# A conditioned attention block on eight cores: one first load for five small tensors, attention values weighed by quarters, and three steps moved

## The chip, the cores and the metric

The kernel runs on the 8 cores of one Trainium2 chip. Each core works on its own 4 of 32 batches and never talks to the others. The metric is the device time in microseconds of the slowest core.

## What is computed

The reference, cut to what matters (every linear layer has its bias, and the heads are 16 of 8 features each; 128 tokens of 128 features per batch):

```python
x = rmsnorm(tokens, attn_norm_w)
scale, shift = jnp.split(modulation @ film_w.T + film_b, 2, axis=-1)
x = x * (1.0 + 0.1 * jnp.tanh(scale))[:, None, :] + shift[:, None, :]
q, k, v = jnp.split(x @ qkv_w.T + qkv_b, 3, axis=-1)          # split into heads, rope on q and k
tokens = tokens + merge_heads(masked_attn(q, k, v, valid)) @ out_w.T + out_b
query, src = rmsnorm(tokens, sq_norm_w), rmsnorm(seq_tokens, s_norm_w)
attended = merge_heads(masked_attn(cq, ck, cv, svalid)) @ mha_out_w.T + mha_out_b   # cross attention
update = attended * valid_rows
gate = jax.nn.sigmoid(jnp.concatenate([tokens, update], axis=-1) @ gate_w.T + gate_b)
tokens = tokens + gate * update
g, val = jnp.split(rmsnorm(tokens, ffn_norm_w) @ gu_w.T + gu_b, 2, axis=-1)
return tokens + jax.nn.silu(g) * val @ down_w.T + down_b
```

## The kernel before

The program is written engine by engine, with semaphores between the engines; each engine does its work in the order in which it is written. There is no scheduler.

**Units.** A unit is one attention of one batch: units 0 to 3 are the self attention of the four batches, 4 to 7 the cross attention. The 16 heads of a unit go in four quarters of 4 heads. For each quarter TensorE makes the scores twice: once with queries on the partitions ("a", L319), from which VectorE takes the row maxima (`maxima`, L862, tile `top`), and once with keys on the partitions ("b", L325), with the maxima added (L311), from which ScalarE takes the exponentials (`exps`, L697, tile `probs`). TensorE then multiplies by the values (`weigh`, L349, into `ps_o`), and VectorE divides by the row sums (`divide`, L870 to L880: `turned`, `inverse`, `quotient`, `att`).

**Bursts.** `burst(k)` interleaves two quarters of "a" of one unit with two quarters of "b" of the unit before. Between the bursts TensorE does the rest. After an odd burst come `turn_tops` (L334, the maxima turned), `weigh` in two halves of 8 heads, each behind its exponentials, between the halves the turned root of the second norm (`turn_root`, L376), and last the cross query (`dense`, L267), which needs VectorE's `norm2` (L892). After an even burst comes the output product (`out_product`, L361) and one further product. In an odd burst the mean square of a batch (`mean_square`, L370) stands in the middle. The small products take turns in the PSUM banks G0 and G1: `take` picks the one that was used longest ago.

**The start.** SyncE loads `x_in` of the first two batches, then the film weights into `we`, then the identity `eye`; ScalarE's queue loads `col` (28 columns of biases, norm weights and selectors) and then `mask_u`, one row of 512 bytes per partition that is read 128 times. TensorE turns `x_n` with `eye` (`turn`, L247), ScalarE scales it by the film values into `xm` (L671), and 16 products (`rotated`, L256) make rotated and unrotated queries and keys of batches 0 and 1. Warm-up products on zeros (`warm_up`, L232) stand between these steps. On GpSimd stand `pick` (L617, a copy of a column of `col`), the root of the first norm (`root`, L545), and later the sum of the rope halves (`add_turned`, L579).

## Time and profile before

| | |
|---|---|
| median of 2 runs | 88.04 us (87.92 to 88.15) |
| profiled execution | 87.95 us; the span of its slowest core (core 1) is 86.2 us, 1.75 us less |
| spans of the other cores | 84.7 to 85.8 us |
| busy shares of core 1 | PE 90%, PE weight load 69%, VectorE 61%, ScalarE 52%, GpSimd 33% |
| out of HBM | 2.80 MB at 36 GB/s over the span |

The span runs from the first to the last instruction of a core; 1.75 us of the time lie outside of it. A busy PE is a pipeline with something in it, so its 90% do not say that the work fills it.

### The profile page before, as it was taken

What the parts mean: (1) busy time and instruction counts of PE and PEld (TensorE: products, weight loads), DVE (VectorE), ACT (ScalarE), POOL (GpSimd) and SP (SyncE); (2) the same over time, 40 slices, a digit from 0 to 9 for tenths busy, and PEclk for the clock granted to TensorE, in tenths of its full rate; (3) what the DMA queues carried; (4) which work ended last, traced back from release to release, by engine and by line L of the source; (5) the groups of instructions that cost most, each with busy time, mean ns of one, the idle gap of its engine ahead of it and who ended that gap; (6) DMA issues with size and microseconds to landing.
All of it is one profiled execution on the core that took longest, in us unless ns stands there. A gap on an engine that the chain in (4) does not pass through costs nothing.

```text
span 86.2 us, 2711 instructions; the slowest of 8 cores (84.7 to 86.2 us)
## 1 busy us (share of the span) xinstructions
PE 77.5 (90%) x1111; PEld 59.6 (69%) x1111; DVE 52.5 (61%) x132; ACT 45.1 (52%) x116; POOL 28.7 (33%) x63
## 2 busy tenths in 40 slices
PE   3937999799989999999999999798999999999970
PEld 1315795588967658858667667666786779889950
DVE  4514268999577478478777577677701667648340
ACT  2801908747698773773572572773628825521200
POOL 7940052666800226525525624604201200340000
PEclk9999999999999999999999999999999999999998
DMA  0765598700000000000000000000000000100111
GB/s 18 137 129 152 87 341 195 239 4 8 4 8 0 4 8 0 0 8 0 0 0 8 4 0 8 0 0 8 0 0 0 8 0 0 30 0 8 30 30 30
DMA packets 2484, 3.24 MB, mean 38 GB/s; under 512 B 412, under 2 KB 1820, under 8 KB 2472
## 3 DMA queue, kind: packets, MB, share of 16 engines
q1 hardware_dynamic: 2184, 2.99, 13.3%
q10 hardware_dynamic: 288, 0.08, 1.0%
q8 instruction: 9, 0.15, 0.7%
q14 instruction: 3, 0.02, 0.1%
HBM read 2.80 MB, written 0.26 MB: 36 GB/s over the span
## 4 chain that ended last, share of the span: by engine, by line
PE 69%; ACT 12%; DMA 7%; issue 5%; DVE 4%; SPq 1%; DVEq 0%
PE ps_a L319 10%; ACT probs L697 8%; DMA eye<-tables 7%; PE ps_o L349 7%; PE ps_g L256 6%; PE ps_b L325 5%; PE ps_g L399 4%; PE ps_g L319 4%; PE ps_g L267 4%; PE ps_g L413 3%; PE ps_a L301 3%; PE ps_b L232 2%; PE ps_b L399 2%; PE ps_g L262 2%; PE ps_b L311 2%
## 5 line engine op out<-in xcount | busy, mean ns | idle before, releaser
L697 ACT ACTIVATE probs<-ps_b 128x512 f32<-128x512 f32 x30 | 16.7, 595 | 12.3 <-PE ps_b L325 12.3
L325 PE MATMUL ps_b<-by_head,keys 32*128 32x128 f32 x240 | 17.7, 274 | 0.0
L862 DVE TENSOR_REDUCE top<-ps_a 128x4 f32<-128x512 f32 x21 | 13.9, 684 | 5.9 <-PE ps_a L319 3.2
L319 PE MATMUL ps_a<-keys,by_head 32*128 32x128 f32 x168 | 17.0, 275 | 0.0
L325 PEld LDWEIGHTS ps_b<-by_head,keys 32*128 32x128 f32 x240 | 16.2, 186 | 0.0
L319 PEld LDWEIGHTS ps_a<-keys,by_head 32*128 32x128 f32 x168 | 15.7, 186 | 0.2
L349 PE MATMUL ps_o<-probs,v_pad 128*32 128x128 f32 x256 | 10.3, 279 | 0.7 <-ACT probs L697 0.2
L541 POOL TENSOR_TENSOR rt<-ms,minus_half 128x1 f32<-128x1 f32 x8 | 4.4, 551 | 18.4 <-ACT ms L708 18.4
L319 PE MATMUL ps_g<-keys,by_head 32*128 32x128 f32 x72 | 10.1, 274 | 0.0
L319 PEld LDWEIGHTS ps_g<-keys,by_head 32*128 32x128 f32 x72 | 9.3, 186 | 0.1
L349 PEld LDWEIGHTS ps_o<-probs,v_pad 128*32 128x32 f32 x256 | 6.0, 109 | 2.9 <-ACT probs L697 1.8
L591 POOL TENSOR_TENSOR by_head<-cross_q,col 128x512 f32<-128x512 f32 x4 | 4.5, 1128 | 10.0 <-ACT cross_q L690 10.0
L862 DVE TENSOR_REDUCE top<-ps_g 128x4 f32<-128x512 f32 x9 | 6.2, 686 | 2.4 <-PE ps_a L319 2.4
L311 PE MATMUL ps_b<-top_t,ones_mask 32*128 32x512 bf16 x30 | 7.2, 385 | 0.4
L232 PE MATMUL ps_b<-warm 128*128 128x512 bf16 x13 | 6.1, 628 | 1.3 <-POOL warm L609 1.3
L256 PE MATMUL ps_g<-xm,we 128*128 128x128 f32 x32 | 5.9, 353 | 0.6 <-ACT xm L671 0.6
L256 PEld LDWEIGHTS ps_g<-xm,we 128*128 128x128 f32 x32 | 5.6, 261 | 1.3 <-issue 1.2
L870 DVE STREAM_TRANSPOSE turned<-ps_o 128x256 f32<-128x256 f32 x8 | 3.6, 450 | 4.4 <-PE ps_o L349 4.4
L301 PE MATMUL ps_a<-ones_mask,pick 32*128 32x512 bf16 x21 | 6.1, 384 | 0.0
L703 ACT ACTIVATE top_t<-ps_g 128x512 bf16<-128x512 bf16 x8 | 4.8, 602 | 1.1 <-PE ps_g L334 1.1
L605 POOL CAST top_part<-top 128x16 bf16<-128x16 f32 x8 | 2.0, 254 | 9.2 <-DVE top L862 8.8
L545 POOL TENSOR_TENSOR rt<-ms,minus_half 128x2 f32<-128x2 f32 (+1 forms) x3 | 2.4, 813 | 6.5 <-ACT ms L741 5.5
(174 smaller groups left out, 161.8 us busy)
## 6 DMA issues: line engine op xcount, KB each, us to landing
wl<-w_late SPq DMA_DIRECT2D x1, 960.0 KB, 6.5
x_in<-x_tok SPq DMA_DIRECT2D x2, 128.0 KB, 2.7
we<-w_early SPq DMA_DIRECT2D x1, 256.0 KB, 5.4
s_in<-side_tok SPq DMA_DIRECT2D x1, 256.0 KB, 2.8
wm<-w_mid SPq DMA_DIRECT2D x1, 256.0 KB, 3.1
x_t<-x_feat SPq DMA_DIRECT2D x1, 256.0 KB, 3.4
out<-result SPq DMA_DIRECT2D x4, 64.0 KB, 1.6
we<-w_early SPq DMA_DIRECT2D x1, 128.0 KB, 5.0
```

The source lines that it names most:

```text
L232: pe.matmul(ps_b[k % 2][:, :], warm[:, 0:128], warm[:, :], start=True, stop=True)
L256: mm = pe.matmul(to[:, of(i)], we[:, w, :], xm[:, of(b)], start=True, stop=True)
L301: pe.matmul(bank_of_a(n, j)[:, :].rearrange("q (h k) -> q h k", h=HT), pick[rows, :], ones_mask[rows, of(b)].unsqueeze(1).to_broadcast([QU ...
L311: pe.matmul(bank_of_b(n, j)[:, :], ones_mask[rows, of(b)], top_t[rows, n % 2, :], start=True, stop=False)
L319: mm = pe.matmul(bank_of_a(n, j)[:, of(h)], by_head[ph][rows, b, h, :], keys[ph][rows, of(b)], start=False, stop=h == HT - 1)
L325: mm = pe.matmul(bank_of_b(n, j)[:, of(h)], keys[ph][rows, of(b)], by_head[ph][rows, b, h, :], start=False, stop=h == HT - 1)
L349: mm = pe.matmul(ps_o[32 * c:32 * c + 32, u * 256:(u + 1) * 256].rearrange("p (b r q) -> p r b q", r=2, q=32)[:, r], v_pad[ph][:, b, at:at ...
L399: mm = pe.matmul(to[:, of(j)], wl[:, at + j, :], norm3[:, of(b)], start=False, stop=j == CH - 1)
L591: pool.tensor_tensor(by_head[CROSS][:, b, :, :], cross_q[:, of(b)].unsqueeze(1).to_broadcast([D, HT, S]), col[:, C_HEAD:C_HEAD + HT].unsqu ...
L697: act.activation(probs[:, n % 2, j * HT * S:(j + 1) * HT * S], bank_of_b(n, j)[:, :], ACT.Exp, scale=SCALE).then_inc(exp_done, 1)
L703: act.activation(top_t[:, n % 2, :], src[:, :].bitcast(BF16)[:, 0:HT * S], ACT.Copy).then_inc(taken_sem(("top", n)), 1)
L862: dve.tensor_reduce(top[:, n, HT * j:HT * (j + 1)], bank_of_a(n, j)[:, :].rearrange("p (h k) -> p h k", h=HT), AX.X, ALU.max, negate=True) ...
```

## The change

1. **One first load.** Film weights, `eye` and `col` become one tensor `first` of 412 columns (206 KB), one transfer on SyncE's queue behind `x_in`. Everything that waited for one of the three waits for `first_s`: TensorE's film products, VectorE's film values, and GpSimd's `pick`, which stands ahead of the root. ScalarE's queue now begins with `mask_u`.
2. **Warm-ups.** 6, 1, 2 and 3 products instead of 8, 3 and 2; the one is new and stands between the film products and the transposes of `x_n`.
3. **Weighing by quarters.** `weigh` waits for the exponentials of each quarter by itself. For units 1 to 4 the first quarter is done already after the even burst, behind the output product and the further product. The order of the heads in `ps_o` and in the weight matrices changes with it, and so does the layout of the ones in `v_pad`.
4. **Late mean square.** L370 stands one group of heads later in the odd burst, and the cross query goes into the bank of the turned root.
5. **GpSimd.** `mask_cross(b)` waits until VectorE's quotient of unit b + 1 is written, and the first `add_turned` stands ahead of the root of the second pair of batches.

```diff
@@ film, on TensorE
-                pe.wait_ge(wf_s, 16)
-                pe.wait_ge(col_s, 16)
+                pe.wait_ge(first_s, 16)
@@ burst
-                    if h == 2 and squares_of is not None:
+                    if h == HT - 1 and squares_of is not None:
@@ weigh
-            def weigh(n, r):
+            def weigh(n, first, last=None):
-                if r == 0:
-                    taken(pe, "v" if ph == SELF else "cv")
-                    wait(pe, o_taken, n)
-                pe.wait_ge(exp_done, NQ * n + 2 * (r + 1))
-                for j in range(2):
-                    for c in range(4):
-                        h = 8 * r + 2 * c + j
+                for i in range(first, (first if last is None else last) + 1):
+                    if i == 0:
+                        taken(pe, "v" if ph == SELF else "cv")
+                        wait(pe, o_taken, n)
+                    pe.wait_ge(exp_done, NQ * n + i + 1)
+                    r, j = divmod(i, 2)
+                    for c in range(HT):
+                        h = HT * i + c
@@ TensorE's order
             warm_up(WARM_0)
             film()
-            pe.wait_ge(eye_s, 16)
+            warm_up(WARM_1)
...
-                        weigh(n + 1, 0)
+                        weigh(n + 1, 0 if n < 0 else 1, 1)
                     if 0 <= n < NB:
                         turn_root(("r2", n), 2, n)
                     if n >= -1:
-                        weigh(n + 1, 1)
+                        weigh(n + 1, 2, 3)
...
-                        dense(("cq", n), wm[:, W_CQ, :], norm2[:, of(n)])
+                        dense(("cq", n), wm[:, W_CQ, :], norm2[:, of(n)], 1, held_at[("r2", n)][0])
...
+                if n >= 0:
+                    weigh(n + 1, 0)
@@ SyncE
-            sp.dma_start(we[:, W_FILM:W_Q, :], w_early[:, W_FILM:W_Q, :]).then_inc(wf_s, 16)
-            sp.dma_start(eye[:, :], tables[:, I_EYE, :]).then_inc(eye_s, 16)
+            sp.dma_start(first[:, :], firsts).then_inc(first_s, 16)
@@ GpSimd
             def mask_cross(b):
+                pool.wait_ge(quotient_set, b + 2)
                 taken(pool, ("cq", b))
...
-            pool.wait_ge(col_s, 16)
+            pool.wait_ge(first_s, 16)
             pool.tensor_copy(pick[:, :], col[:, C_PICK:C_PICK + 1].to_broadcast([128, 128])).then_inc(pick_set, 1)
...
             pool.wait_ge(pads_set, 5)
+            add_turned(0, (1,))
             pool.wait_ge(mean_set[0], PAIRS)
             root(0, slice(PB, NB))
             pool.wait_ge(root_set[0], PAIRS)
-            add_turned(0, (1,))
@@ ScalarE
-            act.dma_start(col[:, :], cols).then_inc(col_s, 16)
             act.dma_start(mask_u8[:, :], mask.to_broadcast([128, T])).then_inc(mask_s, 16)
```

GpSimd at the start, before: `pick` waits for the small load of the columns, and the root of the second pair stands ahead of the sum of the keys.

```order
L617 CAST pick<-col 128x128 [waits cols_loaded]
L545 ISA
L545 TENSOR_TENSOR rt<-ms,minus_half 128x2 [waits mean0_set,consts_set]
L626 MEMSET v_pad 128x32 [waits cross_pad_cleared,pads_set,root0_set]
...
L545 TENSOR_TENSOR rt<-ms,minus_half 128x2 [waits mean0_set,pads_set]
L579 TENSOR_TENSOR keys<-keys,sined_k 128x128 [waits bank2_emptied,root0_set]
```

The same place now:

```order
L623 CAST pick<-first 128x128 [waits first_loaded]
L548 ISA
L548 TENSOR_TENSOR rt<-ms,minus_half 128x2 [waits mean0_set,consts_set]
L632 MEMSET v_pad 128x8x4 [waits cross_pad_cleared,pads_set,root0_set]
...
L582 TENSOR_TENSOR keys<-keys,sined_k 128x128 [waits bank2_emptied,pads_set]
L548 TENSOR_TENSOR rt<-ms,minus_half 128x2 [waits mean0_set]
```

The wait of `pick` has become the wait for the bundle, and the second root has moved behind the sum of the keys.

TensorE from the output product of batch 2 into the ninth burst, before (`ps_b<-top_t` opens the "b" scores, `ps_a` and `ps_g<-ones_mask` the "a" scores):

```order
L361 MATMUL ps_g<-att,wm 128x128 [waits att_set,bank1_emptied]
L366 MATMUL ps_g<-col,wl 128x1 [waits bank0_emptied,late_loaded]
L301 MATMUL ps_g<-ones_mask,pick 128x512 [waits max_done,cross_heads_masked,bank0_emptied]
L301 MATMUL ps_a<-ones_mask,pick 128x512 [waits max_done]
L311 MATMUL ps_b<-top_t,ones_mask 128x512 [waits exp_done] x2
```

The same place now:

```order
L363 MATMUL ps_g<-att,wm 128x128 [waits att_set,bank1_emptied]
L368 MATMUL ps_g<-first,wl 128x1 [waits bank0_emptied,late_loaded]
L351 MATMUL ps_o<-probs,v_pad 32x4x32 [waits exp_done,o_taken,bank1_emptied]
L351 MATMUL ps_o<-probs,v_pad 32x4x32 x3
L301 MATMUL ps_g<-ones_mask,pick 128x512 [waits max_done,cross_heads_masked,bank0_emptied]
L301 MATMUL ps_a<-ones_mask,pick 128x512 [waits max_done]
L311 MATMUL ps_b<-top_t,ones_mask 128x512 [waits exp_done] x2
```

A quarter of `weigh` has moved in between the further product and the opening of the burst.

TensorE after the ninth burst, before:

```order
L334 MATMUL ps_g<-eye_b,top_part 128x128 x3
L349 MATMUL ps_o<-probs,v_pad 32x4x32 [waits exp_done,o_taken,bank1_emptied]
L349 MATMUL ps_o<-probs,v_pad 32x4x32 x7
L376 MATMUL ps_g<-eye,rt 128x128 [waits root2_set,bank1_emptied]
L349 MATMUL ps_o<-probs,v_pad 32x4x32 [waits exp_done]
L349 MATMUL ps_o<-probs,v_pad 32x4x32 x7
L267 MATMUL ps_g<-norm,wm 128x128 [waits bank0_emptied,bank1_emptied]
```

The same place now:

```order
L334 MATMUL ps_g<-eye_b,top_part 128x128 x3
L351 MATMUL ps_o<-probs,v_pad 32x4x32 [waits exp_done]
L351 MATMUL ps_o<-probs,v_pad 32x4x32 x3
L378 MATMUL ps_g<-first,rt 128x128 [waits root2_set,bank1_emptied]
L351 MATMUL ps_o<-probs,v_pad 32x4x32 [waits exp_done]
L351 MATMUL ps_o<-probs,v_pad 32x4x32 x3
L351 MATMUL ps_o<-probs,v_pad 32x4x32 [waits exp_done]
L351 MATMUL ps_o<-probs,v_pad 32x4x32 x3
L267 MATMUL ps_g<-norm,wm 128x128 [waits bank1_emptied]
```

Twelve of the sixteen matmuls are left here, behind three waits, and the cross query waits for one bank instead of two.

## Rows read from the trace of the kernel before

**Rows 1.** The page: span, and the chain's shares by engine.

```profile
span 86.2 us, 2711 instructions; the slowest of 8 cores (84.7 to 86.2 us)
...
PE 69%; ACT 12%; DMA 7%; issue 5%; DVE 4%; SPq 1%; DVEq 0%
```

**Rows 2.** Chain of waits, core 1, the start: start us, us, what.

```profile
1.65 6.12 DMA eye<-tables
...
7.82 0.69 PE ps_g L247 x2
8.50 1.28 PE ps_b L232 x3
9.78 3.41 PE ps_g L256 x16
13.20 0.80 PE ps_b L232 x2
...
15.21 0.38 PE ps_g L247 x2
...
18.92 1.05 PE ps_g L256 x8
```

**Rows 3.** Timeline, core 1, DMA issues: start us, us, queue, line, what.

```profile
0.74 0.40 ACTq L660 DMA_DIRECT2D col<-cols  x1
1.17 0.45 ACTq L661 DMA_DIRECT2D mask_u<-mask  x1
1.18 0.42 SPq L515 DMA_DIRECT2D we<-w_early  x1
```

**Rows 4.** DMA issues, core 1: KB each, us from issue to landing.

```profile
we<-w_early SPq DMA_DIRECT2D x1, 128.0 KB, 5.0
...
mask_u<-mask ACTq DMA_DIRECT2D x1, 64.0 KB, 6.4
```

**Rows 5.** Timeline, core 1, GpSimd, VectorE and ScalarE at the start.

```profile
3.79 0.29 POOL L617 CAST pick<-col 128x128 bf16<-128x128 f32 x1
4.20 0.72 POOL L545 TENSOR_TENSOR rt<-ms,minus_half 128x2 f32<-128x2 f32 x1
4.95 0.42 DVE L935 TENSOR_TENSOR x_n<-x_in,rt 128x256 f32<-128x256 f32 x1 [1.46 <-POOL rt L545]
...
8.62 0.81 ACT L671 ACTIVATE xm<-ps_g,film 128x128 f32<-128x128 f32 x2 [1.07 <-PE ps_g L247]
```

**Rows 6.** Windows of core 0: ..., granted clock third from the end.

```profile
10.00:11.00 1.00, 1.00 (x7) 1.00 (x7) 0.00 (x0) 0.62 (x4) 0.20 (x1) 0.50 0.35 135
```

**Rows 7.** Timeline, core 1, TensorE: the second half of `weigh` for unit 0.

```profile
24.86 0.64 PE L349 MATMUL ps_o<-probs,v_pad 128*32 128x128 f32 x16 [0.24 <-ACT probs L697]
```

**Rows 8.** Chain of waits, core 1, around the seventh and ninth bursts and unit 5.

```profile
35.22 0.32 PE ps_a L301
...
40.61 1.07 ACT probs L697 x2
41.73 0.37 PE ps_b L311
...
42.56 0.31 PE ps_g L370 x2
...
44.77 0.65 PE ps_o L349 x16
45.42 0.42 PE ps_g L267 x2
...
57.88 0.69 PE ps_o L349 x16
```

**Rows 9.** Timeline, core 1: VectorE's norm2, its quotient, and GpSimd's cross heads.

```profile
33.09 0.29 DVE L875 TENSOR_TENSOR quotient<-turned,inverse 128x128 f32<-128x128 f32 x1
33.15 1.13 POOL L591 TENSOR_TENSOR by_head<-cross_q,col 128x512 f32<-128x512 f32 x1 [2.50 <-ACT cross_q L690]
...
44.76 0.34 DVE L892 SCALAR_TENSOR_TENSOR norm<-t,col,ps_g 128x128 f32<-128x128 f32 x1
```

More of the change, by code:

```diff
@@ L54 @@
 N_C = C_CVB + 1
[L55 to L56 removed]
+N_FIRST = F_COL + N_C
+WARM_0, WARM_1, WARM_2, WARM_3 = 6, 1, 2, 3
 GU_G, GU_VAL, GU_ONES, N_GU = 0, D, 2 * D, 2 * D + CH * S
@@ L65, in wait, with build @@
         eng.wait_ge(sem, value)
-def build(nc, x_tok, x_feat, side_tok, mask, tables, cols, w_early, w_mid, w_late, gu_rows, out):
+def build(nc, x_tok, x_feat, side_tok, mask, tables, firsts, w_early, w_mid, w_late, gu_rows, out):
     with ExitStack() as ctx:
@@ L83, in build @@
         mask_u8 = sb("mask_u8", [128, T], U8)
-        eye = sb("eye", [128, 128])
+        first = sb("first", [D, N_FIRST])
+        film_w, eye, col = first[:, F_FILM:F_EYE], first[:, F_EYE:F_COL], first[:, F_COL:]
         turns = sb("turns", [D, 2, S])
-        col = sb("col", [D, N_C])
         we, wm, wl = sb("we", [D, N_EARLY, D]), sb("wm", [D, N_MID, D]), sb("wl", [D, N_LATE, D])
@@ L134, in build @@
         x_in_s = [sem(f"x{p}_loaded") for p in range(PAIRS)]
-        s_in_s, x_t_s, mask_s, eye_s, turns_s, col_s, wf_s, we_s, wv_s, wm_s, wl_s, gu_s = (sem(n) for n in (
-            "side_loaded", "x_feat_loaded", "mask_loaded", "eye_loaded", "turns_loaded", "cols_loaded", "film_loaded",
+        s_in_s, x_t_s, mask_s, first_s, turns_s, we_s, wv_s, wm_s, wl_s, gu_s = (sem(n) for n in (
+            "side_loaded", "x_feat_loaded", "mask_loaded", "first_loaded", "turns_loaded",
             "early_loaded", "values_loaded", "mid_loaded", "late_loaded", "gu_rows_loaded"))
@@ L624, in _ @@
             for ph in range(2):
-                heads = v_pad[ph][:, :, :].rearrange("t b (n c) -> t (b n) c", c=52)
-                pool.memset(heads[:, :, 16:17], 1.0).then_inc(pads_set, 1)
-                pool.memset(heads[:, :, 35:36], 1.0).then_inc(pads_set, 1)
+                heads = v_pad[ph][:, :, :].rearrange("t b (r j c w) -> t (b r) j c w", j=2, c=HT, w=26)
+                pool.memset(heads[:, :, 0, :, 16:17], 1.0).then_inc(pads_set, 1)
+                pool.memset(heads[:, :, 1, :, 9:10], 1.0).then_inc(pads_set, 1)
             pool.wait_ge(pads_set, 5)
+            add_turned(0, (1,))
             pool.wait_ge(mean_set[0], PAIRS)
@@ L659, in _ @@
         def _(act):
-            act.dma_start(col[:, :], cols).then_inc(col_s, 16)
-            act.dma_start(mask_u8[:, :], mask.to_broadcast([128, T])).then_inc(mask_s, 16)
             def square(n, src, b):
@@ L742, in mean_of_x @@
                                ).then_inc(mean_set[0], 1)
+            act.dma_start(mask_u8[:, :], mask.to_broadcast([128, T])).then_inc(mask_s, 16)
             act.wait_ge(x_in_s[0], 16)
@@ L1054 @@
     down_w = list(given["down_w"].reshape(D, CH, D).transpose(1, 0, 2))
-    kept = np.arange(D).reshape(2, 4, 2, HD).transpose(1, 0, 2, 3).reshape(-1)
+    kept = np.arange(D).reshape(2, 2, 4, HD).transpose(2, 0, 1, 3).reshape(-1)
     shared = {
         "tables": position_tables(),
-        "w_early": turned(*film_w, qkv_w[0], qkv_w[0][swapped], qkv_w[1], qkv_w[1][swapped], qkv_w[2]),
+        "w_early": turned(qkv_w[0], qkv_w[0][swapped], qkv_w[1], qkv_w[1][swapped], qkv_w[2]),
         "w_mid": turned(given["out_w"][:, kept], *in_w),
@@ L1080 @@
             "mask": np.ascontiguousarray(given["mask_BxS_bk0"][own].reshape(1, T)),
-            "cols": np.ascontiguousarray(np.concatenate(
-                [np.stack(columns, axis=1), given["cond_1024"][own].T, picks.astype(np.float32),
+            "firsts": np.ascontiguousarray(np.concatenate(
+                [*(w.T for w in film_w), np.eye(D, dtype=np.float32), np.stack(columns, axis=1), given["cond_1024"][own].T, picks.astype(np.float32),
                  np.stack([qkv_b[2][kept], in_b[2][kept]], axis=1)], axis=1)),
@@ L1088 @@
                            kind="ExternalInput").ap()
-            for name in ("x_tok", "x_feat", "side_tok", "mask", "tables", "cols", "w_early", "w_mid", "w_late",
+            for name in ("x_tok", "x_feat", "side_tok", "mask", "tables", "firsts", "w_early", "w_mid", "w_late",
                          "gu_rows")]
```

35 lines of the change are left out of this document (17 added, 18 removed).

## The prediction

> **What bounds the kernel now.** I read the page first: TensorE holds 69% of the chain that ended last, ScalarE 12%, and one group of a load 7% [rows 1]. So the kernel is a chain of TensorE's own work, broken at a few places where it waits. The chain of waits in order of time shows those places, and the change touches two of them.
>
> The first is the start [rows 2]. From 1.65 to 7.77 us the chain is one small transfer, the identity. Then TensorE turns x_n (7.82), runs three warm-ups (1.28 us), and starts the 16 projections at 9.78. They take 3.41 us, which is half speed: on core 0 the granted clock reads 0.50 in this stretch, the lower of the two levels of 1.2 and 2.4 GHz [rows 6], and 8 such products later take 1.05, so 16 would take 2.10 at the higher one [rows 2]. (Core 1's record says nothing before its first change of clock, but the same 16 products last as long there.)
>
> The second is the stretch from the fourth to the eleventh burst. There the chain changes over to ScalarE's exponentials wherever TensorE has nothing to do but wait for them: once ahead of the second half of the weighing of unit 0 (idle 0.24, then 0.64 of work) [rows 7], and twice around the ninth burst, ahead of it (40.61 to 41.73) and behind it (the second half starts at 44.77 and the cross query follows at 45.42) [rows 8].
>
> **The first load.** What it removes: one transfer of SyncE's queue and one of ScalarE's. What it moves: the mask's transfer to the head of ScalarE's queue, from 1.17 to the place of the columns at 0.74 [rows 3], 0.43 earlier. What it adds: 142 KB in front of everything that needed the identity or a column.
>
> When does the bundle land? Film weights landed at 1.18 + 5.0 = 6.2, the mask at 1.17 + 6.4 = 7.6, the identity at 7.77 [rows 2 to 4]. The order of the issues alone explains it: the film's transfer was issued together with the mask, the identity half a microsecond behind it, and the identity landed 0.2 after the mask though it has half the film's bytes. 64 KB in 6.4 us is also far slower than the film's 128 KB in 5.0, so the mask is what holds the others up. In the changed kernel the bundle is issued at 1.18 and the mask at 0.74: the bundle takes the identity's place, behind the mask. Mask: 7.57 - 0.43 = 7.14. Bundle behind it: the identity needed 0.2 for 64 KB, so 206 KB need about 0.6: 7.7. As the film's 128 KB no longer stand ahead of the mask, up to 0.4 may come off: I take 7.55. Bounds: 6.2 (it keeps the film's place) and 8.2 (the mask isn't faster at all).
>
> The Trainium skill (DMA: Bandwidth & Descriptors, Queues, rings and completion order) says that each DMA engine goes round the queues that have work for it and takes a whole packet of several descriptors from one before it turns to the next. By that rule the order at an engine was x_in, columns, film, mask, identity, and becomes x_in, mask, bundle: it speaks against this change. The trace agrees: film 6.2, mask 7.6, identity 7.8.
>
> Who waits for it? Not only TensorE. On GpSimd `pick` waits for the bundle, and behind `pick` stands the root, for which VectorE waits to make x_n. Before, `pick` ran at 3.79, the root at 4.20, x_n from 4.95 to 5.37, all long before the identity [rows 5]. These 1.58 us were under cover of the load; now they follow it. With 0.1 for two semaphores, the transposes start at 7.55 + 1.68 = 9.23 instead of 7.82: **+1.41**. The film's products and values run beside this piece, as long as they did, so they end with it and don't add.
>
> Warm-ups: between transposes and projections stand two instead of three. At 7.82 + 1.25 the first slice of xm is ready (8.62 + half of 0.81 and a little), and three warm-ups held the projections until 9.78; one fewer is a third of 1.28: **-0.43**, if the clock is low there again. Behind the projections stand three instead of two, 0.80 for two: the first burst then waited for the last of them at 14.00 [rows 2]. A third costs 0 (clock up by then, other waits hide it) to 0.4: **+0.2**. The two that are missing from the first group cost nothing by themselves, since TensorE waits for the load behind them.
>
> GpSimd's sum ahead of the second root: that root now comes after VectorE's rope of batch 0, and the second pair's x_n a little later. Its transposes stand behind a whole burst, at 15.21 [rows 2]; I take 0, with up to 0.2 if VectorE's row of work there becomes late.
>
> Start: 1.41 - 0.43 + 0.2 = **+1.2**.
>
> **Weighing by quarters.** Eight matmuls of a half take 0.64, so a quarter takes 0.3 [rows 7].
> - Unit 0: only the last quarter is left behind the last exponential: -0.3, since the transposes of the side features behind it wait for nothing late.
> - Units 3 and 4 (ninth and eleventh burst): the first quarter goes into the wait of 40.61 to 41.73. The first exponential is ready in its middle, so 0.3 of work fits, and the burst opens when it did. Behind the burst the query would come 0.3 earlier, at 45.1; its other input, VectorE's norm2, ends at 44.76 + 0.34 = 45.10 [rows 8, 9] and is seen a little later, so the gain is cut to about 0.23. Twice: -0.46.
> - Units 1 and 2: ahead of the seventh burst TensorE is not waiting; a product of the values runs up to 35.2 and the burst follows at once [rows 8]. There the moved quarter costs its 0.3 and gives back the same 0.23: +0.07, twice, +0.14.
> - Unit 5: the second half starts at 57.88 behind the exponential [rows 8]; its first quarter can now go ahead, right after the mean square in front of it: between 0 and -0.3, and I take -0.16, as that product uses part of the gap.
>
> Late mean square: L370 (0.31) [rows 8] waits for a square that ScalarE makes during the burst; in the ninth and eleventh burst it comes later than its place, so moving it by one group of heads can give 0 to 0.3 each. I take 0.1, -0.2 in all. Its reader's chain (ScalarE, GpSimd's root, the turned root) gets later by as much as L370 does; its end, the turned root, stands behind the turned maxima and a quarter, and I take no cost for it. The query in the bank of the turned root drops the wait for ScalarE's `top_t`; without that the quarters' gain would be eaten there, so it is part of the sum above.
>
> Middle: -0.3 - 0.46 + 0.14 - 0.16 - 0.2 = **-1.0**. Bounds: -0.3 (only unit 0, if VectorE or ScalarE is next in line everywhere) and -1.4 (each of five units gives its full quarter).
>
> **GpSimd's cross heads** wait for VectorE's quotient. Before, they started at 33.15 while the quotient ran from 33.09 for 0.29 [rows 9]; the wait moves them by 0.3. Queued behind it on GpSimd are the split of the feed-forward bias and `split_tops`; TensorE wants their results only behind the next burst. 0, between -0.1 and +0.2.
>
> **Sum.** 87.95 + 1.2 - 1.0 = 88.15, say 88.2. The profiled run was 0.1 under the median of 88.04; the difference is inside the forecast's grain.
>
> **Rivals.**
> - *The bundle keeps the film's place* and lands at 6.2. The transposes then start at 6.2 + 1.68 = 7.9, as before; the start gives -0.2, the whole 87.95 - 0.2 - 1.0 = 86.8. For it: the film's landing, and one transfer fewer. Against it: the mask moves ahead. The Trainium skill (DMA: Bandwidth & Descriptors, Bandwidth) says that transfers under 64 KB are dominated by their descriptors, which favours one large load; no row here shows a gain from it. Chance 0.2.
> - *The clock.* TensorE's first stretch is shorter by two warm-ups and its wait longer, up to 9.2. If the clock still stands at the lower level when the first bursts run, these take twice as long: the first burst fills 14.00 to 15.21, and eight projections behind it take 1.05 [rows 2]; these 2.2 us of work would cost as much again, and I take 1.6 of it. 88.15 + 1.6 = 89.8, slower. It decides if the clock rises more than 1.2 us later than it did. For it: the long wait at the start; against it: it rose during the projections, and they shift as a whole. Chance 0.15.
> - *The quarters give nothing*: VectorE's norm2 and the first exponential are as late as TensorE. Middle -0.3, time 88.9. For it: norm2 ends 0.3 ahead of the query. Against it: unit 0, where no such input exists. Chance 0.2.
>
> **How the numbers follow.** The forecast has the chance 0.45. The range reaches from the first rival (86.8) to the last bounds of the start with the clock (89.8): 86.7 to 89.8, with about 0.1 left out on each side. A measurement of this kernel tells 2% from no change, 1.76 us: faster means under 86.3, which needs the first rival and the middle's full bound (0.06); slower means over 89.8, half of the clock's case and a late landing with little from the quarters (0.12); the rest, 0.82, is no change.
>
> **What would show it.** In the changed kernel's chain: the bundle from 1.2 to about 7.5; then GpSimd's `pick` and root and VectorE's x_n on the chain, which they were not; transposes at 9.2. From there to the ninth burst the lead must shrink: no idle time ahead of unit 0's last quarters beyond 0.3, the ninth burst opening as long behind the eighth as before, and the cross query about 0.2 after norm2's old distance. I am wrong if the bundle lands ahead of the mask, if x_n is not behind it, or if the time from the tenth burst to the end changes by more than 0.4, where I see only unit 5.

## The result and the profile after

The kernel before takes 88.19 us (median of 42 executions), the changed one 88.66 (43). The ratio is 1.0057, with a 95% interval of 1.0041 to 1.0073: 0.5 us slower, which counts as no change at 2%. The forecast was 88.2. The time falls inside its class and range, but between the likeliest case (88.2) and the third rival (88.9), nearer to the rival, and as the experiments show, two of its terms missed by 0.6 and 0.9 us in opposite directions. Every ratio in this document is of fast executions only: those in the slower state that some runs fall into are left out of it (five of seven of the kernel that issues the mask late, at most one of any other), while the medians given beside the ratios count all.

The profiled execution of the changed kernel took 88.93 us. Its page, for core 3:

```profile
span 87.2 us, 2709 instructions; the slowest of 8 cores (85.3 to 87.2 us)
PE 76%; DMA 7%; ACT 6%; DVE 4%; issue 3%; POOL 1%; POOLq 0%; DVEq 0%; ACTq 0%
...
L597 POOL TENSOR_TENSOR by_head<-cross_q,first 128x512 f32<-128x512 f32 x4 | 4.2, 1039 | 9.5 <-DVE quotient L880 9.5
```

Beside [rows 1]: ScalarE's share of the chain fell from 12% to 6%, as the quarters were meant to do, and TensorE's rose from 69% to 76% by about as much. These shares look as if a wait was exchanged for work; the lengths of the stages below show where.

The chain of waits of the same core at the start, in order of time:

```profile
0.74 5.84 DMA x_in<-x_tok
...
6.61 0.70 ACT junk L668 x4
...
7.40 0.30 ACT ms L745
...
7.87 0.70 POOL rt L548
...
8.59 0.43 DVE x_n L940
...
9.07 0.69 PE ps_g L247 x2
9.76 0.85 PE ps_b L233 x2
10.62 3.62 PE ps_g L256 x16
14.24 0.89 PE ps_b L233 x3
15.12 0.32 PE ps_a L301 x2
```

GpSimd's root and VectorE's x_n stand on the chain, which they did not in [rows 2]. But what they wait for on this core is not the bundle. It is x itself, whose transfer the change does not touch: issued at 0.74 as before, it is in at 6.58. In the kernel before, ScalarE's first square of x on core 1 could start at 2.97:

```profile
2.97 0.31 ACT L664 ACTIVATE junk<-x_in 128x128 bf16<-128x128 f32 x1
```

On core 0 of the changed kernel it is the bundle that gates (timeline; in brackets the idle time before and what ended it):

```profile
6.88 0.29 POOL L623 CAST pick<-first 128x128 bf16<-128x128 f32 x1 [3.02 <-DMA first<-firsts]
7.21 0.72 POOL L548 TENSOR_TENSOR rt<-ms,minus_half 128x2 f32<-128x2 f32 x1
...
7.97 0.43 DVE L940 TENSOR_TENSOR x_n<-x_in,rt 128x256 f32<-128x256 f32 x1 [4.47 <-POOL rt L548]
...
8.45 0.69 PE L247 MATMUL ps_g<-first,x_n 128*128 128x128 f32 x2
```

This is the step that the forecast described: `pick`, root, x_n and transposes one behind the other, 1.57 us from `pick` to the transposes. The same stretch on core 0 of the kernel before, for its lengths:

```profile
8.00 0.44 PE L247 MATMUL ps_g<-eye,x_n 128*128 128x128 f32 x2 [1.12 <-DMA eye<-tables]
8.27 0.81 PE L232 MATMUL ps_b<-warm 128*128 128x512 bf16 x3
9.16 3.55 PE L256 MATMUL ps_g<-xm,we 128*128 128x128 f32 x16
```

The transposes and warm-ups here ran mostly at the higher level of the clock: from 8.00 to 9.20 the granted clock of this core reads 0.90, and on core 3 of the changed kernel, whose transposes take 0.69, it reads 0.50.

Over the eight cores, ScalarE's first square of x starts at 5.59 (median; before 3.01), the transposes run at 8.26 (7.70), the projections at 9.67 (9.00), the first burst at 14.15 (13.35).

The single core misleads in the middle, too: core 3 of one run and core 1 of the other differ at the start by what loads happened to do. From the first burst on, however, the eight cores of a run agree to 0.02 us in the length of every stage (but for unit 0 on one core of the last column), so that lengths can be compared across runs. I took, on each core, the starts of the rows that bound a stage, and of the eight differences the median. A unit runs from one cross query (L267 out of norm2) to the next; unit 1 begins at the transposes of the side features. The first gate product is the one out of `upd` (L386). "Middle alone" and the columns behind it are experiments below.

| stage, us | before | changed | middle alone | no early quarter | quarter inside | late mean square | short maximum |
|---|---|---|---|---|---|---|---|
| first burst to side transposes (unit 0) | 11.50 | 11.28 | 11.28 | 11.28 | 11.28 | 11.50 | 11.28 |
| unit 1 | 6.74 | 6.96 | 6.96 | 6.63 | 6.64 | 6.75 | 6.85 |
| unit 2 | 6.60 | 6.79 | 6.79 | 6.45 | 6.45 | 6.60 | 6.74 |
| unit 3 | 6.57 | 6.43 | 6.43 | 6.43 | 6.64 | 6.57 | 6.35 |
| unit 4 | 6.57 | 6.43 | 6.44 | 6.43 | 6.63 | 6.57 | 6.36 |
| to the first gate product | 2.81 | 2.79 | 2.79 | 2.79 | 2.79 | 2.81 | 2.82 |
| from there to the last result | 29.18 | 29.14 | 29.13 | 29.13 | 29.14 | 29.18 | 29.13 |
| in unit 3: product of outputs to turned maxima | 3.00 | 3.05 | 3.05 | 3.01 | 3.21 | 2.99 | 3.00 |
| in unit 3: turned maxima to cross query | 1.89 | 1.77 | 1.77 | 1.77 | 1.78 | 1.89 | 1.66 |
| in unit 2: product of outputs to turned maxima | 3.03 | 3.41 | 3.41 | 3.03 | 3.03 | 3.02 | 3.38 |

Before to changed: -0.22 in unit 0, +0.22 and +0.19 in units 1 and 2, -0.14 in each of units 3 and 4, -0.06 behind them. The whole middle gives 0.15, where the forecast had 1.0. In unit 3 that is +0.05 ahead of the turned maxima, -0.12 from there to the query, and -0.07 between the query and the next product of the outputs; for the last piece no run shows a cause.

### The profile page after: what moved, and what is told of

It reads as the page before. It is cut to its first block, busy times and chain, and to the rows that moved or that the text cites. A ratio compares the mean times of both kernels' runs of the same rounds, so it can differ in the third digit from the quotient of the medians.

```text
span 87.2 us, 2709 instructions; the slowest of 8 cores (85.3 to 87.2 us)
## 1 busy us (share of the span) xinstructions
PE 76.2 (87%) x1110; PEld 58.0 (67%) x1110; DVE 52.6 (60%) x132; ACT 45.3 (52%) x116; POOL 28.5 (33%) x63
## 4 chain that ended last, share of the span: by engine, by line
PE 76%; DMA 7%; ACT 6%; DVE 4%; issue 3%; POOL 1%; POOLq 0%; DVEq 0%; ACTq 0%
PE ps_o L351 12%; PE ps_a L319 10%; DMA x_in<-x_tok 7%; PE ps_g L256 7%; PE ps_b L325 4%; PE ps_g L401 4%; PE ps_g L319 4%; PE ps_a L301 4%; PE ps_g L267 4%; PE ps_g L415 3%; PE ps_g L334 3%; PE ps_b L401 2%; PE ps_g L262 2%; PE ps_b L233 2%; ACT probs L701 2%
## 5 line engine op out<-in xcount | busy, mean ns | idle before, releaser
L867 DVE TENSOR_REDUCE top<-ps_a 128x4 f32<-128x512 f32 x21 | 13.9, 684 | 6.6 <-PE ps_a L319 3.6
L351 PE MATMUL ps_o<-probs,v_pad 128*32 128x128 f32 x256 | 11.8, 282 | 0.8 <-ACT probs L701 0.8
L867 DVE TENSOR_REDUCE top<-ps_g 128x4 f32<-128x512 f32 x9 | 6.2, 686 | 2.6 <-PE ps_a L319 2.6
L597 POOL TENSOR_TENSOR by_head<-cross_q,first 128x512 f32<-128x512 f32 x4 | 4.2, 1039 | 9.5 <-DVE quotient L880 9.5
L311 PE MATMUL ps_b<-top_t,ones_mask 32*128 32x512 bf16 x30 | 6.4, 384 | 0.2
L233 PE MATMUL ps_b<-warm 128*128 128x512 bf16 x12 | 5.4, 588 | 1.3 <-POOL warm L615 1.3
L301 PE MATMUL ps_a<-ones_mask,pick 32*128 32x512 bf16 x21 | 5.8, 385 | 0.0
L401 PEld LDWEIGHTS ps_g<-norm,wl 128*128 128x128 f32 x32 | 4.2, 192 | 0.1
```

The costliest lines, as they stand in the source:

```text
L233: pe.matmul(ps_b[k % 2][:, :], warm[:, 0:128], warm[:, :], start=True, stop=True)
L301: pe.matmul(bank_of_a(n, j)[:, :].rearrange("q (h k) -> q h k", h=HT), pick[rows, :], ones_mask[rows, of(b)].unsqueeze(1).to_broadcast([QU ...
L311: pe.matmul(bank_of_b(n, j)[:, :], ones_mask[rows, of(b)], top_t[rows, n % 2, :], start=True, stop=False)
L351: mm = pe.matmul(ps_o[32 * c:32 * c + 32, u * 256:(u + 1) * 256].rearrange("p (b r q) -> p r b q", r=2, q=32)[:, r], v_pad[ph][:, b, at:at ...
L401: mm = pe.matmul(to[:, of(j)], wl[:, at + j, :], norm3[:, of(b)], start=False, stop=j == CH - 1)
L867: dve.tensor_reduce(top[:, n, HT * j:HT * (j + 1)], bank_of_a(n, j)[:, :].rearrange("p (h k) -> p h k", h=HT), AX.X, ALU.max, negate=True) ...
```

## The experiments

Ratios are to runs of the kernel before on the same chip, with their 95% interval.

**The two halves apart.** First the kernel before with only the middle's edits, of which these are the head:

```diff
-                    if h == 2 and squares_of is not None:
+                    if h == HT - 1 and squares_of is not None:
...
-                        weigh(n + 1, 0)
+                        weigh(n + 1, 0 if n < 0 else 1, 1)
...
+                if n >= 0:
+                    weigh(n + 1, 0)
...
+                pool.wait_ge(quotient_set, b + 2)
```

Expected: 

> The kernel before, with the middle of the changed kernel alone: quarters, late mean square, the query in the bank of the turned root, GpSimd's wait for the quotient. Loads, warm-ups and GpSimd's order at the start are those of before. By the forecast's own sum for the middle (-1.0): 88.2 - 1.0 = 87.2 us. By what I read in the changed kernel's trace (1.12 us behind the kernel before at the first burst, 1.0 at the last product): 88.0 to 88.1. A third theory: the start costs nothing in the end and the middle costs the whole 0.5; then 88.6 to 88.7.

Measured: 88.19 us, ratio 0.9991 (0.9964 to 1.0019).

Then the kernel before with only the start's edits:

```diff
-            sp.dma_start(we[:, W_FILM:W_Q, :], w_early[:, W_FILM:W_Q, :]).then_inc(wf_s, 16)
-            sp.dma_start(eye[:, :], tables[:, I_EYE, :]).then_inc(eye_s, 16)
+            sp.dma_start(first[:, :], firsts).then_inc(first_s, 16)
...
-            act.dma_start(col[:, :], cols).then_inc(col_s, 16)
```

Expected: 

> The kernel before, with the start of the changed kernel alone (bundled load, mask first, warm-ups, GpSimd's sum ahead of the second root). By the forecast +1.2: 89.4 us. By my reading of the changed kernel: +0.6 to +1.1, 88.8 to 89.3, and nothing later hides it. By the third theory (the start hidden by later waits): 88.2 to 88.3.

Measured: 88.80 us, ratio 1.0067 (1.0035 to 1.0098). The two ratios multiply to 1.0058, the change itself. The middle is worth 0.1 us and the start costs 0.6, and nothing later hides it. The forecast's own terms were -1.0 and +1.2.

**What holds the loads at the start.** Two kernels that differ from the changed one only in the mask's transfer. First the mask is issued behind the first mean of x:

```diff
-            act.dma_start(mask_u8[:, :], mask.to_broadcast([128, T])).then_inc(mask_s, 16)
             act.wait_ge(x_in_s[0], 16)
...
             mean_of_x(0)
+            act.dma_start(mask_u8[:, :], mask.to_broadcast([128, T])).then_inc(mask_s, 16)
```

Expected: 

> The changed kernel, but ScalarE issues the mask's transfer behind its first mean of x instead of first. Theory: the mask is what holds up x_in and the bundle. Then x_in lands at 3 to 4 us instead of 4.4 to 6.6, the bundle at about 5 instead of 6 to 7.2, the transposes run at about 7 instead of 8 to 9, and the projections some 1.5 us earlier; 88.66 - 1.5 = 87.2 us, less if the weights of the projections, which now meet the mask, come late. Rival: the bundle's 206 KB take their 6 us by themselves, whatever stands ahead; then the bundle lands where it did, x_n no longer bounds anything, and the time is 88.4 to 88.7. On the other side: the mask lands behind 11 us and VectorE, which waits for it ahead of the first rotation, comes late; then over 89.

Measured: 0.985 (0.9795 to 0.9906), 86.80 us in the profiled execution. Its chain on core 3:

```profile
0.74 2.28 DMA x_in<-x_tok
3.04 0.70 ACT junk L668 x4
3.85 4.69 DMA mask_u<-mask
8.56 0.70 DVE padded L954
```

x is in at 3.02. The bundle landed 2.7 us after its issue on this core (6.0 in the changed kernel). So the mask held both. The expected other side showed as well: the mask still takes 4.69 us, now beside the loads that follow x, and VectorE's reading of it is on the chain. Whether it is slow by itself, this run does not tell.

Then the mask stays first, but lies in memory as 128 rows:

```diff
-            act.dma_start(mask_u8[:, :], mask.to_broadcast([128, T])).then_inc(mask_s, 16)
+            act.dma_start(mask_u8[:, :], mask).then_inc(mask_s, 16)
...
-            "mask": np.ascontiguousarray(given["mask_BxS_bk0"][own].reshape(1, T)),
+            "mask": np.ascontiguousarray(np.broadcast_to(given["mask_BxS_bk0"][own].reshape(1, T), (128, T))),
```

Expected: 

> The changed kernel, but the mask lies in memory as 128 rows of 512 bytes instead of one row that is read 128 times; queue, place and bytes that land are the same. Theory A: the repeated reading of one row makes that transfer slow, and with it the others beside it. Then the mask lands at about 3 us instead of 5 to 6.8, x_in at 3 instead of 4.4 to 6.6, the bundle at about 5, and the time falls by 1.0 to 1.5 us, to 87.2 to 87.7. Theory B: it is the place in the order and the number of pieces; then mask, x_in and bundle land as in the changed kernel, and the time stays at 88.5 to 88.8.

Measured: 86.72 us, 0.9794 (0.9745 to 0.9844); theory A, and more than it asked for. The DMA view of core 3 for the first 12 us, of the changed kernel (queue: packets, MB, share of the 16 engines; then transfers: KB, us from issue to landing):

```profile
q10 hardware_dynamic: 144, 0.07, 10.3%
...
first<-firsts SPq DMA_DIRECT2D x1, 206.0 KB, 6.0
...
mask_u<-mask ACTq DMA_DIRECT2D x1, 64.0 KB, 6.0
```

And with 128 rows:

```profile
q10 hardware_dynamic: 144, 0.07, 1.9%
...
first<-firsts SPq DMA_DIRECT2D x1, 206.0 KB, 2.7
...
mask_u<-mask ACTq DMA_DIRECT2D x1, 64.0 KB, 2.7
```

The same 144 packets and 0.07 MB on the same queue keep the engines busy for 10.3% of the time in one case and 1.9% in the other. It is the repeated reading of one row that is slow, and what shares the engines with it waits. Why a repeated row is slow, no run here shows.

**Is the bundle the better start, then?** The kernel before with the same 128 rows:

```diff
-            act.dma_start(mask_u8[:, :], mask.to_broadcast([128, T])).then_inc(mask_s, 16)
+            act.dma_start(mask_u8[:, :], mask).then_inc(mask_s, 16)
```

Expected: 

> The kernel before, but the mask lies in memory as 128 rows. Theory A (the repeated reading of one row holds up the loads beside it): the mask lands at about 4 us instead of 5.8 to 7.7, the identity at about 5 instead of 6.9 to 7.95, and the transposes at 5.5 to 6 instead of 7.8, since x_n ended at 5.4 already; the projections then wait for the film's column and their weights, at 7.2 to 7.8 instead of 9.8; 88.2 - 2.0 = 86.2 us. If this start is also better than the bundle's, it is below the changed kernel with the same rows (86.7) by the 0.5 by which GpSimd's root and x_n stand behind the bundle there; if the bundle with its fewer transfers is the better start once the mask is out of the way, it is above it. On the other side: the loads were not the bound but the weights, 88.

Measured: 86.75 us, 0.9833 (0.9785 to 0.988). And the changed kernel with 128 rows and GpSimd's root ahead of the copy that waits for the bundle:

```diff
-            pool.wait_ge(first_s, 16)
-            pool.tensor_copy(pick[:, :], col[:, C_PICK:C_PICK + 1].to_broadcast([128, 128])).then_inc(pick_set, 1)
             pool.wait_ge(consts_set, 3)
             pool.wait_ge(mean_set[0], 1)
             root(0, slice(0, PB))
+            pool.wait_ge(first_s, 16)
+            pool.tensor_copy(pick[:, :], col[:, C_PICK:C_PICK + 1].to_broadcast([128, 128])).then_inc(pick_set, 1)
```

Expected: 

> The changed kernel with the mask as 128 rows, and on GpSimd the first root ahead of the copy that waits for the bundle. Theory (forecast's term of x_n behind the bundle): on the cores on which the bundle lands last (5.8 us on core 5 of the run with rows alone) x_n no longer comes 1.6 us behind it, and xm, which then waits for VectorE's film columns, comes 0.3 to 0.5 earlier; 86.7 - 0.3 = 86.4 us. Rival: the film's products, ScalarE's tanh and VectorE's columns end with x_n, so nothing is gained: 86.6 to 86.8.

Measured: 86.59 us, 0.9818 (0.9783 to 0.9853). Neither decides anything further, and the first, expected at 86.2, misses by 0.5. All three starts with 128 rows lie within each other's intervals, and their first bursts begin at 11.25, 11.68 and 11.48 (median of the cores; order as in the text: before with rows, changed with rows, root ahead). Once the mask is out of the way, one transfer or three makes no difference that these runs can tell. The gain that I gave to the root (0.3) stays open.

What does differ there from core to core, beside the landings, is the clock. In the run with the root ahead the transposes start at 5.82 on core 4 and at 6.02 on core 6, and both cores show them at 0.44. From 8.00 to 9.00 the granted clock is 1.00 on core 4 and 0.50 on core 6 (third from the end):

```profile
8.00:9.00 1.00, 1.00 (x10) 0.93 (x10) 0.85 (x4) 0.62 (x4) 0.10 (x1) 1.00 0.56 124
...
8.00:9.00 1.00, 1.00 (x6) 1.00 (x6) 0.15 (x1) 0.90 (x6) 0.00 (x0) 0.50 0.35 80
```

The 16 projections take 2.02 us on the one and 3.33 on the other, and the first bursts begin at 10.47 and 11.43. So part of what an earlier start gives is lost again on a core whose clock falls early, and the time is that of the slowest core.

**Why the quarters give so little.** First without any quarter ahead of a burst:

```diff
-                        weigh(n + 1, 0 if n < 0 else 1, 1)
+                        weigh(n + 1, 0, 1)
...
-                if n >= 0:
-                    weigh(n + 1, 0)
```

Expected: 

> The kernel before with the middle of the changed kernel, but no quarter goes ahead of a burst: in units 1 to 4 all four quarters stand behind the odd burst. Theory A, from the traces by unit: the early quarter costs what it takes wherever it stands (0.36 to 0.38 in units 1 and 2, 0.24 in units 3 and 4) and gives back 0.11 behind the burst, while the late mean square gives 0.19 in each of units 3 and 4. Then units 1 and 2 last 6.60 us between two cross queries as before (with the early quarter 6.80 to 6.97), units 3 and 4 6.30 to 6.40 instead of 6.44, and the whole is 0.5 to 0.7 us under the kernel before: 87.5. Rival B: a quarter of eight products costs more than half a half, wherever it is (256 weighing products were busy for 11.8 us, 10.3 before); then units 1 and 2 stay above 6.7, and the whole is within 0.2 of the kernel before. The forecast's terms (a hidden quarter in units 3 and 4 gives 0.23 each, late mean square 0.2 in all) make it 1.0 - 0.46 + 0.14 = 0.7 under the kernel before.

Measured: 87.24 us, 0.9898 (0.9868 to 0.9928). The size is a little over that of theory A and of the forecast's terms, the place is not theirs. Units 3 and 4 stay at 6.43, and the gain comes from units 1 and 2, which fall below the kernel before (6.45 against 6.60 in unit 2). So B is out, as is the claim in A that the late mean square gives 0.19 a unit. In units 3 and 4 the early quarter costs nothing (0.05, as the forecast had it) and gives nothing; in units 1 and 2 it costs 0.38 ahead of the burst, the table's last line. Weighing by quarters behind the burst gives 0.11 to 0.15 a unit without any early quarter; the query's other bank is part of this run, and its share was not tried apart.

Next, the early quarter of units 3 and 4 inside the burst, and none in units 1 and 2 (`early` is the unit whose quarter the burst takes in):

```diff
-                        weigh(n + 1, 0 if n < 0 else 1, 1)
+                        weigh(n + 1, 1 if n >= 2 else 0, 1)
...
-                if n >= 0:
-                    weigh(n + 1, 0)
...
+                if early is not None:
+                    weigh(early, 0)
                 for n, j in e:
```

Expected: 

> As the run without early quarters, but in units 3 and 4 the first quarter stands inside the ninth and eleventh burst, behind the openings that need no exponential and ahead of those that do. Theory A (the quarter in front displaced these openings from the wait for the exponential, which was their cover): the burst's products of heads begin as long behind the product of the outputs as in the kernel before (1.27 us, with the quarter in front 1.51), units 3 and 4 last 6.2 to 6.3, and the whole is 0.8 to 1.0 us under the kernel before: 87.2 to 87.4, lower than without early quarters. Rival C: the exponentials and norm2 bound the cross query, so that a hidden quarter changes nothing: units 3 and 4 as without early quarters, 6.35 to 6.4.

Measured: 87.86 us, 0.9957 (0.9932 to 0.9983). Both theories miss. Units 3 and 4 got longer, 6.64. The timeline of unit 3 on core 1 (L365 the product of outputs, L301 openings that need no exponential, L353 the quarter, L313 the openings that need one, L336 the turned maxima):

```profile
39.54 0.46 PE L365 MATMUL ps_g<-att,wm 128*128 128x128 f32 x2
...
40.35 0.38 PE L301 MATMUL ps_a<-ones_mask,pick 32*128 32x512 bf16 x1
40.66 0.43 PE L353 MATMUL ps_o<-probs,v_pad 128*32 128x128 f32 x8
...
41.02 0.39 PE L313 MATMUL ps_b<-top_t,ones_mask 32*128 32x512 bf16 x2
...
42.75 0.40 PE L336 MATMUL ps_g<-eye_b,top_part 128*128 128x128 bf16 x4
```

The openings are not ready early enough to stand in the wait. The second starts only at 40.35, 0.81 behind the product of outputs (without the quarter, at 0.81 as well), so the quarter behind it fills the end of the wait and runs over: the openings that need an exponential start 1.48 behind the product of outputs, where the second of them starts at 1.28 without the quarter and at 1.32 with the quarter in front. From there to the turned maxima it is 1.73 in all three. The cover is in front of the openings, where the change had put the quarter.

The late mean square as the only edit of the kernel before:

```diff
-                    if h == 2 and squares_of is not None:
+                    if h == HT - 1 and squares_of is not None:
```

Expected: 

> The kernel before, with the mean square behind the third group of heads instead of the second as its only change. By the traces by unit: units 3 and 4 get shorter by 0.19 each (from the first product of heads to the turned maxima 1.54 instead of 1.73), units 1 and 2 stay; 0.4 under the kernel before, 87.8. By the forecast 0.2 in all: 88.0. Rival: the later mean square makes norm2 and with it the cross query late, which only the quarters hide; then units 3 and 4 keep their 6.57 and the time stays.

Measured: 88.10 us, 0.9985 (0.996 to 1.0011). Every unit has the length that it had (6.75, 6.60, 6.57, 6.57). It is worth 0: TensorE lost nothing to the square. In units 3 and 4 on core 1 the square ends 0.09 ahead of L370 in the kernel before and 0.32 ahead with the edit, and TensorE's idle time ahead of L370 is the same 0.12 in both. The rival does not hold either: in unit 3 the stretch up to the turned maxima is not shorter (2.99 against 3.00) and the stretch behind them not longer (1.89 in both).

**What holds the cross query.** Behind the turned maxima 1.77 us pass to the cross query, with the early quarter and without. The timelines of unit 3, of the kernel before on core 1, for its ends (norm2 stands in [rows 9]):

```profile
40.47 0.46 PE L361 MATMUL ps_g<-att,wm 128*128 128x128 f32 x2
...
43.47 0.40 PE L334 MATMUL ps_g<-eye_b,top_part 128*128 128x128 bf16 x4
...
45.35 0.48 PE L267 MATMUL ps_g<-norm,wm 128*128 128x128 f32 x2
```

of the changed kernel on core 3 (L334 turned maxima, L867 the second maximum, L897 norm2, L267 the cross query):

```profile
41.71 0.49 PE L363 MATMUL ps_g<-att,wm 128*128 128x128 f32 x2
...
42.63 0.43 PE L351 MATMUL ps_o<-probs,v_pad 128*32 128x128 f32 x8 [0.32 <-ACT probs L701]
...
44.76 0.40 PE L334 MATMUL ps_g<-eye_b,top_part 128*128 128x128 bf16 x4
45.09 0.42 PE L351 MATMUL ps_o<-probs,v_pad 128*32 128x128 f32 x8
...
45.70 0.80 PE L351 MATMUL ps_o<-probs,v_pad 128*32 128x128 f32 x16
46.54 0.46 PE L267 MATMUL ps_g<-norm,wm 128*128 128x128 f32 x2
...
45.45 0.68 DVE L867 TENSOR_REDUCE top<-ps_a 128x4 f32<-128x512 f32 x1
46.05 0.34 DVE L897 SCALAR_TENSOR_TENSOR norm<-t,first,ps_g 128x128 f32<-128x128 f32 x1
```

and of the kernel without early quarters on core 1:

```profile
42.47 0.40 PE L334 MATMUL ps_g<-eye_b,top_part 128*128 128x128 bf16 x4
...
43.62 0.64 PE L351 MATMUL ps_o<-probs,v_pad 128*32 128x128 f32 x16
44.24 0.46 PE L267 MATMUL ps_g<-norm,wm 128*128 128x128 f32 x2
...
43.76 0.34 DVE L897 SCALAR_TENSOR_TENSOR norm<-t,col,ps_g 128x128 f32<-128x128 f32 x1
```

In both, norm2 ends 0.14 to 0.15 ahead of the cross query (46.39 to 46.54, 44.10 to 44.24). Without early quarters TensorE weighs up to the query without a gap; in the changed kernel its last sixteen products take 0.80 instead of 0.64, as they wait inside. The query seems to start at the later of two moments. In the changed kernel and without early quarters it starts 0.15 behind norm2's end in all four units (cores 1 and 3 read); in the kernel before norm2 is 0.26 ahead, and the query starts 0.21 behind the start of the last weighing product. To see whether VectorE is what holds it, in the kernel with the middle alone VectorE took its second maximum over half the keys (the maxima over the other 64 are left out):

```diff
-                for step in a_steps(k):
-                    maxima(*step)
+                for i, step in enumerate(a_steps(k)):
+                    maxima(*step, i == 1 and not even and 0 <= n < NB)
```

Expected: 

> The kernel before with the changed middle, but behind the odd bursts of units 1 to 4 VectorE takes the second maximum over half the keys, so that norm2, which stands behind it, comes about 0.3 us earlier (what is left out: the maxima of two tiles of heads over the other 64 keys). It asks what holds the cross query at 1.77 us behind the turned maxima although the early quarter has taken 0.3 of TensorE's work out of this stretch. If VectorE's norm2 holds it: 1.77 becomes 1.60 to 1.70, 0.3 to 0.6 us in all. If ScalarE's last exponential and the quarter behind it hold it: 1.75 to 1.78, and the time of 88.2 stays.

Measured: 87.67 us, 0.9933 (0.9904 to 0.9962), unit 3 on core 1:

```profile
42.01 0.40 PE L334 MATMUL ps_g<-eye_b,top_part 128*128 128x128 bf16 x4
...
42.94 0.80 PE L351 MATMUL ps_o<-probs,v_pad 128*32 128x128 f32 x16
43.67 0.49 PE L267 MATMUL ps_g<-norm,wm 128*128 128x128 f32 x2
...
42.70 0.42 DVE L870 TENSOR_REDUCE top<-ps_a 128x4 f32<-128x256 f32 x1
43.05 0.35 DVE L900 SCALAR_TENSOR_TENSOR norm<-t,col,ps_g 128x128 f32<-128x128 f32 x1
```

The maximum is 0.26 shorter, norm2 ends 0.27 ahead of the query, and 1.77 becomes 1.66. VectorE held it, by 0.11. The next limit stands right behind: the last sixteen products still take 0.80, and the query again starts 0.20 behind the start of the last of them. Of the 0.11 unit 3 keeps 0.08, the units 1 and 2 0.11 and 0.05.

**Together.** The changed kernel with 128 rows and the root ahead, first with the quarter inside the burst, then without early quarters. The first differs from the root-first run by

```diff
-                        weigh(n + 1, 0 if n < 0 else 1, 1)
+                        weigh(n + 1, 1 if n >= 2 else 0, 1)
...
+                if early is not None:
+                    weigh(early, 0)
```

Expected: 

> The changed kernel with the mask as 128 rows, GpSimd's first root ahead of the copy that waits for the bundle, and the first quarters of units 1 to 4 as in the run with the quarter inside the burst. If start and middle add up: 86.6 (the same start with the changed kernel's middle) less 0.7 to 0.9: 85.7 to 85.9 us, faster than both kernels by over 2%. If the earlier start only moved the wait to the mask or to ScalarE's heads: 86.3 or more.

Measured: 86.01 us, 0.9759 (0.9721 to 0.9796), between the two. The sum had counted on a gain from the quarter inside the burst; here too units 3 and 4 last 6.63.

The second differs from the root-first run by

```diff
-                        weigh(n + 1, 0 if n < 0 else 1, 1)
+                        weigh(n + 1, 0, 1)
...
-                if n >= 0:
-                    weigh(n + 1, 0)
```

Expected: 

> The start of the run with rows and the first root ahead, and the middle without early quarters. If the pieces add up: from the first burst to the first gate product 40.02 us instead of 40.69, and 86.6 - 0.7 = 85.9 us, by the first burst at 11.5 to 12 (median of the cores). Rival: a first burst that comes earlier meets a wait of its own (ScalarE's heads, the weights of the values), and the time stays at 86.0 to 86.3 as with the quarter inside the burst.

Measured: 85.82 us, 0.9719 (0.9681 to 0.9758), 2.8% below the kernel before, and below the changed one by 0.9719/1.0057, 3.4%. Its page:

```profile
span 84.1 us, 2709 instructions; the slowest of 8 cores (81.6 to 84.1 us)
PE 78%; ACT 8%; DVE 4%; DMA 3%; issue 3%; POOL 1%; DVEq 0%; POOLq 0%; ACTq 0%
```

Start and middle add up: against the root-first run's 86.59 it is 0.77 lower (0.9 by the ratios), and the table's lengths from the first burst to the first gate product differ by 40.69 - 40.02 = 0.67. The transfer's share of the chain fell from 7% to 3%.

## Why the prediction came out as it did

The time was right to 0.5 us by luck: a start that cost half of what I gave it met a middle that gave almost nothing. By steps:

- *The bundle lands at 7.55, behind the mask* (bounds 6.2 to 8.2). Order right, time 1 us off: `pick`, which starts with the landing, runs at 6.64 (median of the cores). The first in line of ScalarE's queue got ahead by more than its 0.43 of issue; the mask's median from issue to landing is 5.4 instead of 6.2. And what the step did not see: it goes at the expense of x. The Trainium skill (DMA: Bandwidth & Descriptors, Queues, rings and completion order) says that an engine goes round the queues that have work. I applied this to mask and bundle alone, though the diff puts mask and x on two queues at the same moment. The rows agree with the rule: x, untouched, is squared from 5.59 instead of 3.01.
- *x_n behind the bundle, 1.68*. Right where the bundle gates: from `pick` to transposes 1.57 on core 0 and 1.62 between the medians. On cores 3 and 7 (and by 0.1 on core 1) x gates instead, by the same path without `pick`. The term: +0.56 by the medians (7.70 to 8.26) instead of +1.41. On core 3 the transposes start at 9.07, close to my 9.23, but behind x.
- *One warm-up fewer, -0.43*. Right only on the core from which I read it [rows 2]. From the transposes to the projections, cores 1, 5, 6 and 7 of the kernel before take 1.76 us and the other four 1.16, and there the transposes ran at the higher level, and the three warm-ups with them or for the most part, as the rows of core 0 above show (0.44 and 0.81, where core 1 has 0.69 and 1.49). In the changed kernel all eight take 1.41, with transposes of 0.69: -0.35 on four cores, +0.25 on the other four. *A third warm-up behind, +0.2*: from projections to first burst 4.35 and 4.48 between the medians, +0.13, and 4.36 and 4.41, +0.05, as the median of each core's own length. *GpSimd's sum ahead of the second root, 0*: right behind the first burst, as unit 0 lasts 11.50 with the start alone, as before.
- Start: up to the first burst these make +0.8 (13.35 to 14.15) for the two profiled runs; the run with the start alone gives +0.6 (0.3 to 0.9). Forecast +1.2.
- *Unit 0, -0.3*: -0.22. The idle time that could be won was 0.24 [rows 7]; a quarter cannot save more than the wait that it fills.
- *Units 3 and 4, -0.46 with the quarter in the wait*: the quarter is indeed hidden (0.05 each), but the gain behind the burst is 0.12 and not 0.23, and it comes without an early quarter as well. This is the step that failed most: I set the query's floor at norm2's end and a little, and measured the gain from the chain's 45.42 [rows 8]. The little is 0.15, and the query's first product starts at 45.35. So 0.10 (45.10 + 0.15 against 45.35) was to be had, and a quarter weighed ahead of the burst could not raise it. The third rival had this mechanism. *Units 1 and 2, +0.14*: +0.41, as the quarter costs 0.38 in unit 2 and the return is 0.19.
- *Late mean square, -0.2*: 0, shown by the run with it alone. *Unit 5, -0.16*: -0.06, with all that lies behind the fourth query.
- *GpSimd's cross heads, 0*: nothing waited for them; the share of the 0.15 that is theirs was not tried by itself.
- *Rivals*. The clock: the transposes run at the lower level on all cores now (0.69 on each), but the granted clock is back at 1.00 ahead of the first burst on the seven cores that record the change, and the first burst's products of heads take 0.61 to 0.63 us on every core of both kernels, so the late rise did not happen. The bundle in the film's place: no, it lands behind the mask. Of the signs that I named, the landing behind the mask and the time behind the tenth burst held, x_n behind the bundle held on most cores, the transposes at 9.2 did not (8.26 by the median), and the one that priced the middle failed: the lead was to shrink on the way to the ninth burst, and by the table it grew by 0.19 over units 0 to 2.

## What to carry to other kernels

A small transfer that reads one row of memory over and over need not be cheap (64 KB here, 1.9 us of 88.7): look for it among the first loads, and give it real rows before reordering the rest. When a stage has three engines that finish within 0.1 us of each other, taking work from one of them wins only that 0.1; write down each engine's finish at the stage's end, with the time that a result takes to be seen, before pricing a move. And read a start from all cores, not the slowest: lengths inside the kernel agreed to 0.02 us, landings differed by up to 2, and on two cores whose starts lay 0.2 apart the level of the clock set the first bursts 0.96 apart.

## What the runs showed of the hardware

- The mask's 64 KB took 4.6 to 6.5 us from issue to landing in the kernel before, 4.2 to 6.0 when issued first, 4.3 to 5.4 when issued behind x, and 2.7 to 3.2 when issued first as 128 separate rows (2.6 to 4.4 in the kernel before with rows). In the changed kernel with rows the bundle, too, was in 2.7 to 3.1 us after its issue on seven of eight cores (4.6 on core 5), beside 4.7 to 6.0 with the row read 128 times.
- GpSimd's cross heads took 1.13 us when they began 0.06 behind the start of VectorE's quotient [rows 9], and 1.04 behind its end (the page above), in all four batches and also with the middle alone. The Trainium skill (SBUF — State Buffer, SBUF: two separate sides) says that an operation of VectorE with two inputs in SBUF and one of GpSimd that reads it exclude each other for a whole instruction. By that, as an estimate from the page's rule and rows 9, the heads would have stood still for what was left of the quotient's 0.29, 0.23 us. The rows show 0.09, so the sign agrees and the size does not; the measurement decides.
